# Unread matmuls of constants ahead of TensorE's waits in two attentions and a mixture's entry

### What is the reference?

```python
x = x + self_attention(layernorm(x))        # causal, 16 query heads of 16, one shared key/value head
x = x + cross_attention(layernorm(x), ctx)  # 32 heads of 8, rotary angles from given positions
x = x + mixture(layernorm(x))               # 16 experts, top 4 of each token, and one shared gated expert
```

### What was edited?

A helper, `busy`, issues `n` bfloat16 matmuls of two constants (an identity as weights, the causal mask as up to 512 moving columns) into a region of PSUM that the next real matmuls overwrite. Ninety such matmuls are put ahead of waits, and some waits are reordered so that those which protect the region stand ahead of them. Ten float32 matmuls of 256 columns stand ahead of the mixture's first transposes. No result of them is read. The diff, without unchanged context that says nothing more:

```diff
+def busy(nc, g, dst, n):
+    cols = dst.shape[-1]
+    for _ in range(n):
+        nc.tensor.matmul(dst, g["identb"][:], g["mask_s"][:].rearrange("p c n -> p (c n)")[:, 0:cols], start=True, stop=True)
...
 # self-attention, shifted(b)
             need(pe, x_added, b - 2)
-            need(pe, g["cross"]["xcT_done"], crossed(b))
+            if crossed(b) > 0:
+                busy(nc, g, s2[:, 0, 0, :], 3)
+                pe.wait_ge(g["cross"]["xcT_done"], crossed(b))
...
 # self-attention, scores(b, c)
-            pe.wait_ge(stack_in[b % SL], 16 * 4 * (b // SL + 1))
             if b == 0:
                 pe.wait_ge(g["ready"]["built"], 6)
                 pe.wait_ge(g["ready"]["mask_in"], 256)
+                pe.wait_ge(g["ready"]["wT_out"], 11)
+            need(pe, max_done, 2 * b)
+            if b < 3:
+                busy(nc, g, s1[:, 1, :], 5)
+            pe.wait_ge(stack_in[b % SL], 16 * 4 * (b // SL + 1))
             if there(c):
                 pe.wait_ge(exp_done, 2 * c + 1)
-            if b == 0:
-                pe.wait_ge(g["ready"]["wT_out"], 11)
-            need(pe, max_done, 2 * b)
...
 # cross-attention
+    DRAIN = NH - 3
...
 # shifted(h)
+            need(pe, oT_done, (h - 4) // 2 + 1)
+            need(pe, exp_done, 2 * h)
+            if h < 3:
+                busy(nc, g, s2[:, 1, 1, :], 3)
             pe.wait_ge(mrow_in[(h // 2) % 2], 16 * (h // 4 + 1))
             pe.wait_ge(max_done, 2 * min(h + 2, NH - 1) + 1)
-            need(pe, exp_done, 2 * h)
...
-            need(pe, oT_done, (h - 4) // 2 + 1)
...
 # scores(h, c): the wait for qk_in moves behind the others
             need(pe, max_done, 2 * h)
             need(pe, mT_out, h // 2)
+            if h in (2, 3):
+                busy(nc, g, s1[:, 1, :], 14 - 5 * (h - 1))
+            if u == 0:
+                pe.wait_ge(qk_in[b % SL], STACK * (b // SL + 1))
...
 # sums, b = batch(c - 2)
+            if c > DRAIN:
+                busy(nc, g, s1[:, 1, :], 5 if c < NH else 3)
             pe.wait_ge(sums_out, b + 1)
...
 # transposes of the output, b = batch(c - 3)
+            if c > DRAIN:
+                busy(nc, g, s1[:, 1, :], 2 if c < NH else 4)
             pe.wait_ge(o_normed, b + 1)
...
 # transposes of the normed input, b = batch(c + 7)
-            pe.wait_ge(xn_done, b + 1)
-            pe.wait_ge(ctx_in[b % 2], 16 * (b // 2 + 1))
...
             need(pe, v_out, min((c + 1) // 2, NB - 1) + 1)
+            if c < 0:
+                busy(nc, g, s2[:, 1, 0, :], 6)
+            pe.wait_ge(xn_done, b + 1)
+            pe.wait_ge(ctx_in[b % 2], 16 * (b // 2 + 1))
...
 # output projection, b = batch(c - 3)
+            if c >= DRAIN:
+                busy(nc, g, s1[:, 1, :], 2)
             pe.wait_ge(oT_done, b + 1)
...
 # mixture, TensorE's first instructions
+            for b in range(10):
+                nc.tensor.matmul(s2[:, 0, 1, 0:D], ident[:], x[:, b, :], start=True, stop=True)
             transposes(0)
```

More of the change, by code:

```diff
@@ L819, in scores @@
             b, u = h // 2, h % 2
-            if u == 0:
-                pe.wait_ge(qk_in[b % SL], STACK * (b // SL + 1))
             if h == 0:
```

### What does the profiler show before the change?

One profiled execution on the slowest core, in us unless ns is written; L12 is line 12 of the kernel. 1 busy time (PEld: TensorE's weight loads), 2 busy tenths in 40 slices (PEclk: granted clock), 3 DMA queues, 4 the chain that ended last, 5 costly groups with the idle time before them and its releaser, 6 DMA issues. The chain is left out here.

```text
span 730.6 us, 18365 instructions
## 1 busy us (share of the span) xinstructions
PE 668.4 (91%) x6839; PEld 511.6 (70%) x6839; DVE 379.7 (52%) x814; ACT 287.1 (39%) x646; POOL 326.4 (45%) x421
## 2 busy tenths in 40 slices
PE   4799999876899999999875899899999999999997
PEld 4677777545787878787752588667777777777885
DVE  3566654436466666665417899643222222222678
ACT  1455555431244444444533622133433333333321
POOL 2357644343112121211004532567777777776332
PEclk9999999989699999999976999999999999999999
DMA  7000000001121111111006891133333333332871
GB/s 211 14 14 10 10 10 14 14 16 26 21 35 29 34 29 33 30 33 25 11 2 205 220 253 33 32 93 102 106 104 101 102 107 103 102 102 88 286 254 43
DMA packets 49556, 55.85 MB, mean 76 GB/s; under 512 B 8462, under 2 KB 43776, under 8 KB 49472
## 3 DMA queue, kind: packets, MB, share of 16 engines
q1 hardware_dynamic: 39124, 33.16, 17.0%
q0 software_dynamic: 7584, 20.72, 8.9%
q10 hardware_dynamic: 2764, 0.80, 0.5%
HBM read 34.34 MB, written 14.55 MB: 67 GB/s over the span
## 5 line engine op out<-in xcount | busy, mean ns | idle before, releaser
L1555 PE MATMUL s<-wx,routed_out 128*128 x316 | 109.4, 469 | 0.3 <-issue 0.3
L1405 DVE TENSOR_TENSOR routed_out<-s,routed_out 128x176 f32<-128x176 f32 x79 | 27.0, 342 | 142.3 <-ACT routed_out L1252 142.1
L736 ACT ACTIVATE b_pt<-s 128x1024 f32<-128x1024 f32 x64 | 63.5, 1020 | 76.4 <-PE s L788 76.4
L1193 POOL DMA_INDIRECT slot_rows<-stage,dest x79 | 78.1, 989 | 28.9 <-issue 19.8
L1166 POOL DMA_INDIRECT routed_in<-normed_rows,token x79 | 77.2, 977 | 24.0 <-issue 20.6
L1574 PE MATMUL last<-wx,routed_out 88*128 x316 | 81.5, 380 | 0.6 <-DVE routed_out L1410 0.6
L718 DVE TENSOR_REDUCE b_mx<-s 128x8 f32<-128x1024 f32 x32 | 39.2, 1224 | 70.8 <-PE s L833 70.8
L1555 PEld LDWEIGHTS s<-wx,routed_out 128*128 128x128 f32 x316 | 54.8, 193 | 18.2 <-issue 1.7
L1174 POOL TENSOR_TENSOR h_full<-h_full,silu_gate 128x512 f32<-128x512 f32 (+1 forms) x24 | 34.8, 1450 | 69.4 <-ACT h_full L1233 69.4
L1574 PEld LDWEIGHTS last<-wx,routed_out 88*128 88x128 f32 x316 | 53.6, 190 | 5.6 <-issue 1.4
L1258 ACT COPY stage<-last 128x256 f32<-128x256 f32 x79 | 29.4, 372 | 61.5 <-PE last L1574 61.5
(11 more groups left out here) (271 smaller groups left out, 1387.7 us busy)
## 6 DMA issues: line engine op xcount, KB each, us to landing
wx<-slot_rows SPq DMA_DIRECT2D x16, 512.0 KB, 8.8
b_qk<-b_rot SPq DMA_DIRECT2D x128, 32.0 KB
wx<-in_w_gate SPq DMA_DIRECT2D x4, 528.0 KB
wx<-in_w_up SPq DMA_DIRECT2D x4, 528.0 KB
wx<-in_w_down SPq DMA_DIRECT2D x4, 528.0 KB
x_sb<-in_x SPq DMA_DIRECT2D x4, 512.0 KB, 6.4
normed_rows<-stage SPq DMA_DIRECT2D x4, 512.0 KB, 3.6
out<-x_sb SPq DMA_DIRECT2D x16, 128.0 KB, 3.5
```

The source lines that it names most:

```text
L736: nc.scalar.activation(pt[:, c % 2, u].rearrange("p h q -> p (h q)"), s2[:, u].rearrange("p a n -> p (a n)"), ACT.Exp, scale=HD_B ** -0.5) ...
L1193: nc.gpsimd.indirect_dma_start(out=slot_rows[:, :], out_offset=bass.IndirectOffsetOnAxis(ap=dest[:, n:n + 1].bitcast(U32), axis=0), in_=ys ...
L1555: last = nc.tensor.matmul(s2[:, n % 2, 0, 0:2 * FE], xT[:, n % 2, P * k:P * k + P], wx[:, bass.ds(e, 1), 2 * FE * k:2 * FE * k + 2 * FE].r ...
```

### What were the times without the change?

| what | value |
|---|---|
| median of 3 runs | 739.42 us (735.72 to 746.05) |
| the profiled execution's own time | 732.41 us |
| its span | 730.6 us |
| TensorE busy | 668.4 us, 91% of the span |
| mean granted TensorE clock | 0.958 |
| granted clock, 140 to 200 us (the passage) | 0.80 |
| granted clock, 360 to 380 and 380 to 420 us | 0.83 and 0.83 |
| router matmuls (L1452), first group of four, then the later ones | 3.25 us, then 1.89 us |
| TensorE idle ahead of the mixture's first transposes (L1443, at 391.11 us) | 5.67 us |

### Faster or slower?

Run time went down by 2.7%.

The kernel takes 719.55 us (median of 4 runs, 717.07 to 726.17) against 738.84 us before: a ratio of 0.973, 95% interval 0.968 to 0.979, 19.3 us less. The profiled execution took 726.17 us, a span of 724.4 us at a mean granted clock of 0.980; the other three had 0.992 to 0.995. Medians are over all runs of a kernel; ratios and their intervals leave out runs over 1.5% above its fastest.

What follows compares the result with a forecast made beforehand. TensorE was taken as nearly the limit, but at the lower clock. Of about 18 us lost, 12 were counted; less filler costs of 1.3 and perhaps 1 us, about 10 came off 739.4 us: 729 us, between 718 and 738.

Steps and rivals of the forecast that it cites:

- the passage: Groups at 141 to 145, 157 to 165 and 181 to 196 us, said to lose about 1.7, 2.7 and 5.4 us.
- the last steps: The attentions' last steps, TensorE busy 4.26 of 5 us at clock 0.54; slowed groups there said to lose 3.6 us.
- the mixture's first groups: The mixture's first transposes and router matmuls, said to lose 2 us on the path that sets the end.
- the first batches: The stretch from 25 to 45 us, said to lose up to 3 us to the low clock.
- counting two thirds: Of about 18 us in slowed groups, 12 us counted, for later waits on other engines and partly filled gaps.
- six fillers without a wait: Ahead of the transposes at 183.9 us, where there was no idle time; said to cost 1.3 us.
- the estimate from shorter matmuls: 240 more bfloat16 columns add 103 ns, so a 512-column filler takes 0.22 us at full clock, 0.44 at half.
- The slow outcome: Clock falls anyway, ninety fillers at 0.44 us overrun waits by half of 39 us: about 757 us; slower by over 2%: 0.05.

### Why was the prediction right in its direction and half as large as it should have been?

The forecast was 10 us less, 729 us, with a chance of 0.70 for a change within 2%; measured were 19.3 us less (738.84 to 719.55 us). Their main cause is the one that was forecast: unread matmuls (fillers) in TensorE's waits keep its clock at 2.4 GHz, where the work behind those waits used to run at 1.2. With all fillers taken out and the new order of waits kept, the kernel took 751.6 us, and on the same chip 718.1 us with them (the first time 753.3 us, and 719.6 us with them on another chip); the mean clock was 0.91 to 0.93 without and 0.976 to 0.995 with them. A group of 32 matmuls behind a wait for a DMA went from 2.09 to 1.17 us.

The Trainium skill says the same of the clock: by its page "TensorE: Matmul & The Clock Gate" (Part 1: The HAM clock gate) the default is the throttled state, which activity releases, and half and full rate are the two states to be seen. By that rule fillers in a wait can pay where the work behind them was slow, and the traces agree: from 160 to 165 us the clock is 0.50 in a trace of the kernel before and 1.00 after.

**The places.** The stages counted in the forecast are the ones that gained. With one group of fillers at a time, in the new order, each group shortened its own stretch: in the traces the passage by 10.2 us, the last steps with the mixture's first groups by 7.9, the first batches by 5.5, some 24 us against a trace without fillers. The whole change is 33.7 us shorter than that trace where its clock does not fall in the last steps, and 25.4 us where it does.

**The step that failed: counting two thirds.** The forecast found about 18 us of slowed groups and counted 12, "because some of these groups are followed by waits for other engines anyway and some gaps are filled only partly". Little of such a loss is to be seen. From the first trace of the kernel before, which was sized (span 730.6 us), to a trace of the change in which the clock does not fall (716.1 us), the first batches gained 2.5 us (of up to 3 found), the passage 7.7 (of 9.8, less 1.3 for six fillers without a wait), the last steps 2.9 (of 3.6) and the mixture's first groups 1.8 (of 2): 14.8 us, where the sum of 18 less 2 for the fillers says 16 and the forecast took 10. In all four places four fifths or more of the time that was found came back.

**The base was a short execution.** The rest of the miss is the trace that was sized. It took 732 us, 7 us under the median of the runs, and what set it apart was this very loss. In a second trace of the same kernel (742.7 us) the granted clock is 0.70 from 140 to 200 us and 0.52 from 200 to 215, instead of 0.80 and 1.00, and the stretch with the passage, from the self-attention's batch 10 to the cross-attention's half 27, takes 241.0 us instead of 232.8; the change brings it to 225.1. From this second trace the change returns 24.8 us of span. The forecast took its 10 us off the median of 739.4 us, but had read them from the shorter execution.

**What the fillers cost.** One costs 0.21 us, near the estimate from shorter matmuls (0.22). The six where no idle time had been put off the next group by 1.31 us (estimated 1.3). This term held.

**What was not forecast: the new order of waits costs some 10 us by itself.** The forecast has no term for it. Without fillers the new order took 753.3 and 751.6 us, against 742.6 and 742.7 of the kernel before. One of its parts is the cause: with the waits ahead of the cross-attention's shifted scores put back the kernel took 737.4 us against 743.3. With the new order 0.24 us of idle time stands ahead of the first shifted scores that no projection precedes; there the clock fell in six of seven traces, and the stretch of four halves took 28.3 to 28.5 us instead of 22.9 to 23.1. In four traces with the old order there, the idle time stands ahead of the weighted values instead, and the clock stays. That this idle time is what lets the clock fall is read from where the falls stand, since no run moved the idle time alone; and with these waits put back two of ten runs still took 751.5 and 751.7 us. Each group of fillers alone was run in the new order and about made up for its cost, and so measured nothing against the kernel before (744.5, 741.3 and 743.3 us against 742.6).

**The other side.** The slow outcome (the clock falls all the same and the fillers run at half rate) did not come: the fillers took 0.21 us each.

Open is what decides whether the clock falls at that idle time: two traces of the changed kernel differ there, with the same 0.24 us. Open, too, is why it fell in one of two traces with all the fillers, but in all five with one group of them or none. The Trainium skill's page "TensorE: Matmul & The Clock Gate" (Part 1: The HAM clock gate) says of a kernel's start that the number of slow matmuls there varies from run to run; the two traces show such a difference deep inside a kernel (726.2 and 717.9 us). The changed kernel with that one order put back was not run.

### What carries over to other kernels?

Where a chain of TensorE's groups runs at half its clock behind short waits, price the lost time from the same groups at either level, and count nearly all of it if the chain does not wait for another engine behind them. Take more than one profile of a kernel whose clock falls, since one execution can miss a fall that most have. Moving waits to make room for fillers is a change with its own price: run it without the fillers before crediting or blaming them.

### What did the runs show of the hardware that was not expected?

TensorE's own work can take tens of microseconds to bring its clock back. In the last steps of one trace of the change it stood at 0.50 for 24 us, until the first filler there. Without fillers (second trace) it stood at 0.50 for some 41 us, from 356.84 us on, with TensorE busy for 4.25 to 5.00 of every 5 us from 360 to 395 us, and came back without a filler. In the first trace of the kernel before, the last steps' own work brought it back within some 8 us. Busy time by stretch of the second trace without fillers, and TensorE's timeline where its clock came back:

```profile
365.00:370.00 5.00, 5.00 (x68) 3.83 (x66) 1.24 (x2) 1.44 (x2) 0.00 (x0) 0.50 0.00 0
370.00:375.00 5.00, 5.00 (x50) 4.25 (x42) 2.35 (x2) 1.44 (x4) 0.00 (x0) 0.50 0.00 0
375.00:380.00 5.00, 5.00 (x69) 3.97 (x68) 0.78 (x2) 2.08 (x3) 0.00 (x0) 0.50 0.03 7
```

```profile
391.44 1.94 PE L824 MATMUL last<-b_pt,b_v 128*32 128x128 f32 x32
...
396.78 1.70 PE L824 MATMUL last<-b_pt,b_v 128*32 128x128 f32 x32
399.20 1.11 PE L867 MATMUL last<-gather,b_sums 128*128 128x72 f32 x8 [0.71 <-ACT b_sums L762]
```

With the last steps' first bfloat16 fillers it was back within the next group: the output projection behind them took 1.11 and 1.13 us, against 2.07 us without fillers. The Trainium skill's page "TensorE: Matmul & The Clock Gate" (Part 1: The HAM clock gate) has activity release the throttle; a TensorE that the profile shows as busy for 5.00 of 5 us did not release it here for stretch after stretch, and the measurement decides.

And the order of a few waits, which moved an idle time of a quarter of a microsecond by one group, was worth some fourteen: 751.6 and 753.3 us with it ahead of the shifted scores, 737.4 us with it behind them. In the traces 11 of the 14 us lie behind that place, up to the mixture's first transposes.
